# Second layer's attention of an adaLN stack: split operands in every product, output product in the loop, unrolled

## The edit

Every product in this attention reads split operands: q, k, v, the transposed weights, the head's output and the output matrix are each kept as a rounded part and a rest, and a product is three matmuls (rounded by rounded, and the two mixed ones). ScalarE writes the rounded parts and VectorE (for weights GpSimd) the rests. The output product of a head's tile is made in the loop, three steps after its scores, from one head's slice of the output matrix, and is added to x at once, scaled by the tile's root mean square; its gate is multiplied into the output matrix by GpSimd. The projections stand in the first four steps of a head. The mix of the two maps is one VectorE pass in place of two. All 64 steps are written out, with no hardware loop. The next stage's weights are loaded once the last head's have been split.

```diff
+    HEADS = 2 * GROUPS
...
+    PASSES = ((0, 0), (0, 1), (1, 0))
...
-    PLAN = {3: [(None, "v", 1, 0)], 4: [(None, "v", 2, 0)], 5: [(1, "q", 0, 0)], 6: [(1, "q", 0, 1)],
-            7: [(None, "v", 3, 0)], 8: [(1, "q", 1, 0)], 9: [(1, "q", 1, 1)],
-            10: [(0, "q", 0, 0)], 11: [(0, "q", 0, 1)], 12: [(0, "q", 1, 0)], 13: [(0, "q", 1, 1)],
-            15: [(None, "k", 0, 0), (None, "k", 0, 1)], 16: [(None, "k", 1, 0)], 17: [(None, "v", 0, 0)],
-            18: [(None, "k", 1, 1)]}
-    FIRST = [(None, "k", 0, 0), (0, "q", 0, 0), (None, "k", 0, 1), (0, "q", 0, 1), (0, "q", 1, 0), (0, "q", 1, 1),
-             (None, "k", 1, 0), (None, "v", 0, 0), (None, "k", 1, 1)]
...
+    chunks = [(causal_blocks(u % TILES) + 3) // 4 for u in range(STEPS)]
+    before = [sum(chunks[:u]) for u in range(STEPS + 1)]
+
+    groups = [(0, "k", 0, 0), (0, "q", 0, 0), (0, "k", 0, 1), (0, "q", 0, 1), (0, "v", 0, 0), (0, "v", 1, 0)]
+    banks = [1, 3, 4, 5, 6, 7]
+    groups_at = {}
+    for hd in range(HEADS):
+        g = hd // 2
+        plan = [[(hd, "q", 1, m) for m in range(MAPS)]]
+        if hd % 2 == 0:
+            plan += [[(g, "k", 1, m) for m in range(MAPS)], [(g, "v", c, 0) for c in (2, 3)]]
+        elif g + 1 < GROUPS:
+            plan += [[(g + 1, "v", c, 0) for c in (0, 1)], [(g + 1, "k", 0, m) for m in range(MAPS)]]
+        else:
+            plan += [[], []]
+        plan += [[(hd + 1, "q", 0, m) for m in range(MAPS)] if hd + 1 < HEADS else []]
+        for i, whats in enumerate(plan):
+            groups_at[hd * TILES + i] = range(len(groups), len(groups) + len(whats))
+            groups += whats
+            banks += [1, 3][0:len(whats)]
...
+                        for mh, mw in PASSES:
+                            for kk in range(KT):
+                                last = pe.matmul(bank[:, j * VD:(j + 1) * VD], h_part[mh][:, kk, t:t + P],
+                                                 v_part[mw][:, kk, :], start=(mh + mw + kk == 0),
...
-                    pe.matmul(S[m][:, c:e], q[b][m][:, i * P:i * P + P], k[m][:, c:e], start=True, stop=(e < n))
+                q = q_low[hd % 2][m] if i < 4 else q_top[m]
+                at = i % 4 * P
+                for mq, mk in PASSES:
+                    for c in range(0, n, BANK):
+                        e = min(n, c + BANK)
+                        k = k_low[hd // 2 % 2][m] if c == 0 else k_top[m]
+                        pe.matmul(S[m][:, c:e], q[mq][:, at:at + P], k[mk][:, 0:e - c],
+                                  start=(mq + mk == 0), stop=(mq == 1 and e < n))
...
-                    last = pe.matmul(O, mixed_t[:, t % 2, j, :], v[:, j, :], start=(j == 0), stop=(j == n - 1))
+                    v = values_of(hd // 2, j)
+                    for mp, mv in PASSES:
+                        last = pe.matmul(O, pt[u % 2][mp][:, j, :], v[mv][:, j % 4, :], start=(j + mp + mv == 0),
+                                         stop=(j == n - 1 and mp == 1))
...
+            def out(u):
+                pe.wait_ge(att_kept, u + 1)
+                pe.wait_ge(wo_rest, u // TILES + 1)
+                for ma, mw in PASSES:
+                    for kk in range(KT):
+                        last = pe.matmul(W, att[u % 2][ma][:, kk, :], wo_part[u // TILES % 2][mw][:, kk, :],
+                                         start=(ma + mw + kk == 0), stop=(ma == 1 and kk == KT - 1))
+                last.then_inc(outed, 1)
...
+            for s in range(STEPS + 3):
+                if 0 < s < STEPS:
+                    for m in range(MAPS):
+                        scores(s, m)
+                if 1 <= s < STEPS + 1:
+                    turn(s - 1)
+                if 3 <= s:
+                    turn_out(s - 3)
+                for n in groups_at.get(s, []):
+                    group(n)
+                if 2 <= s < STEPS + 2:
+                    values(s - 2)
+                if 3 <= s:
+                    out(s - 3)
+                if s == STEPS + 1:
+                    pe.wait_ge(turned_kept, before[STEPS])
+                if s >= STEPS + 1:
+                    norm.turn(pe, s - STEPS - 1, T)
...
-            pe.wait_ge(wo_scaled, 2 * GROUPS * KT)
-            pe.wait_ge(turned_kept, NT * GROUPS + 2 + CREDIT)
-            for i in range(TILES):
-                if i >= 2:
-                    pe.wait_ge(added, i - 1)
-                for h in range(2 * GROUPS * KT):
-                    last = pe.matmul(S[i % 2][:, 0:D], att[:, h, i * P:i * P + P], wo[:, h, :],
-                                     start=(h == 0), stop=(h == 2 * GROUPS * KT - 1))
-                last.then_inc(outed, 1)
-                if i >= 1:
-                    norm.turn(pe, i - 1, T)
-            norm.turn(pe, TILES - 1, T)
...
+            def split_q(hd):
+                if hd >= 1:
+                    act.wait_ge(q_loaded[hd % 2], 16 * ((hd + 1) // 2))
+                    act.wait_ge(projected, number[hd - 1, "q", 1, 1] + 1)
+                act.activation(wq[hd % 2][:], wq[hd % 2][:], ACT.Copy, scale=SCALE).then_inc(q_scaled, 1)
+                act.wait_ge(q_scaled, hd + 1)
+                act.activation(q_part[0][:], wq[hd % 2][:, 0:NW], ACT.Copy).then_inc(q_rounded, 1)
...
+            def keep_turned(u):
+                for c in range(chunks[u]):
+                    at = before[u] + c
+                    m = min(4, causal_blocks(u % TILES) - 4 * c)
+                    act.wait_ge(turned, at + 1)
+                    if c == 0 and u >= 2:
+                        act.wait_ge(valued, u - 1)
+                    act.activation(pt[u % 2][0][:, 4 * c:4 * c + m, :],
+                                   T[at % 2][:, 0:m * P].rearrange("p (t d) -> p t d", t=m),
+                                   ACT.Copy).then_inc(turned_high, 1)
...
+            def keep_att(u):
+                act.wait_ge(o_turned, u + 1)
+                if u >= 2:
+                    act.wait_ge(outed, u - 1)
+                act.activation(att[u % 2][0][:], TO.rearrange("p (k n) -> p k n", k=KT), ACT.Copy).then_inc(att_high, 1)
...
+            for s in range(STEPS + 3):
+                if s < STEPS:
+                    exps(s, 0)
+                if 3 <= s:
+                    keep_att(s - 3)
+                if s < STEPS:
+                    exps(s, 1)
+                if s == 0:
+                    for n in range(4, 6):
+                        keep_group(n)
+                if 1 <= s < STEPS + 1:
+                    keep_turned(s - 1)
+                for n in groups_at.get(s, []):
+                    keep_group(n)
+                if 2 <= s < STEPS + 2:
+                    keep_o(s - 2)
+                if s < STEPS:
+                    hd, i = s // TILES, s % TILES
+                    if i == 0 and hd + 1 < HEADS:
+                        split_q(hd + 1)
+                    if i == 5 and hd % 2 == 0 and hd // 2 + 1 < GROUPS:
+                        split_kv(hd // 2 + 1)
+                    if s == 2:
+                        split_wo(0)
+                    if i == 4 and hd + 1 < HEADS:
+                        split_wo(hd + 1)
...
+            def mix(u):
+                n = causal_blocks(u % TILES) * P
+                b = u % 2
+                dve.wait_ge(exped, MAPS * u + 2)
...
+                dve.reciprocal(rinv[:, u % 4, :], rsum[:, b, :]).then_inc(inverted, 1)
+                dve.wait_ge(inverted, u + 1)
+                dve.scalar_tensor_tensor(out=ratio[:, b:b + 1], in0=rinv[:, u % 4, 1:2], scalar=lam[:, 5:6],
+                                         in1=rsum[:, b, 0:1], op0=ALU.mult, op1=ALU.mult).then_inc(lam_step, 1)
+                dve.wait_ge(lam_step, 5 + u + 1)
+                if u >= 2:
+                    dve.wait_ge(turned, before[u - 1])
+                dve.scalar_tensor_tensor(out=mixed[:, b, 0:n], in0=ex[b][1][:, 0:n], scalar=ratio[:, b:b + 1],
+                                         in1=ex[b][0][:, 0:n], op0=ALU.mult, op1=ALU.add).then_inc(mixed_done, 1)
+
+            def keep_turned(u):
+                for c in range(chunks[u]):
+                    at = before[u] + c
+                    m = min(4, causal_blocks(u % TILES) - 4 * c)
+                    dve.wait_ge(turned_high, at + 1)
+                    dve.tensor_tensor(pt[u % 2][1][:, 4 * c:4 * c + m, :],
+                                      T[at % 2][:, 0:m * P].rearrange("p (t d) -> p t d", t=m),
+                                      pt[u % 2][0][:, 4 * c:4 * c + m, :], ALU.subtract).then_inc(turned_kept, 1)
+
+            def keep_att(u):
+                dve.wait_ge(att_high, u + 1)
+                dve.tensor_tensor(att[u % 2][1][:], TO.rearrange("p (k n) -> p k n", k=KT), att[u % 2][0][:],
+                                  ALU.subtract).then_inc(att_kept, 1)
+
+            def add(u):
+                i = u % TILES
+                dve.wait_ge(outed, u + 1)
+                dve.wait_ge(rms_done, u + 1)
+                if u >= TILES:
+                    dve.wait_ge(added, u - TILES + 1)
```

(206 more changed lines are left out.)

480 lines of the change are left out of this document (196 added, 284 removed).

## The program it belongs to

```python
q = q.reshape(B, S, H // 2, 2, D)
k = k.reshape(B, S, KV // 2, 2, D)
v = v.reshape(B, S, KV // 2, 2 * D)
...
def attn_map(qi, ki):
    s = jnp.einsum('bqhd,bkhd->bhqk', qi, ki) * scale
    s = jnp.where(causal, s, neg)
    return jax.nn.softmax(s, axis=-1)
p1 = attn_map(q[:, :, :, 0], k[:, :, :, 0])
p2 = attn_map(q[:, :, :, 1], k[:, :, :, 1])
...
p = p1 - lam * p2
o = jnp.einsum('bhqk,bkhe->bqhe', p, v)
rms = jax.lax.rsqrt(jnp.mean(o * o, axis=-1, keepdims=True) + EPS)
o = o * rms * subln_w
o = o * (1.0 - LAMBDA_INIT)
o = o.reshape(B, S, H * D)
return o @ out_w.T + out_b
```

## Where the time went without the edit

| | us |
|---|---|
| median of 3 runs (1639.12 to 1644.88) | 1639.92 |
| the profiled execution's own time | 1631.46 |
| its span | 1629.8 |
| second layer's attention, first matmul to start of the next stage | 725 to 1207 |
| of it the output products at the end | about 1145 to 1203 |

### Its profile

The page is one execution under the profiler, slowest core; times in us unless marked ns, Lnnn a source line. Parts: engine busy times, 40 slices in busy tenths (PEclk is TensorE's granted clock), DMA queues, the critical chain, the costliest instruction groups (busy, mean ns, idle before and its releaser), DMA issues. The chain is left out here.

```text
span 1629.8 us, 23908 instructions
## 1 busy us (share of the span) xinstructions
PE 1403.1 (86%) x8052; PEld 1115.4 (68%) x8052; DVE 1021.4 (63%) x2272; ACT 679.5 (42%) x1621; POOL 248.0 (15%) x401
## 2 busy tenths in 40 slices
PE   5999999999998819129999999999989899899526
PEld 4899899899896517115777777776877466688215
DVE  3677676776766702356878868787334378743784
ACT  3666565665654103023444443444022255531521
POOL 2211001011001251532111111112000000000000
PEclk8999999999998758559999999999989999989858
DMA  5000000000001318210000000000210200000000
GB/s 191 14 14 21 14 8 21 14 14 14 1 22 40 137 31 280 71 67 15 23 8 17 13 1 23 0 1 0 98 37 22 88 1 2 1 14 1 26 0 26
DMA packets 18235, 56.54 MB, mean 35 GB/s; under 512 B 4058, under 2 KB 7978, under 8 KB 16976
## 3 DMA queue, kind: packets, MB, share of 16 engines
q1 hardware_dynamic: 11984, 47.96, 8.6%
q0 software_dynamic: 3840, 5.14, 1.0%
q10 hardware_dynamic: 2304, 2.10, 0.4%
HBM read 51.10 MB, written 9.44 MB: 37 GB/s over the span
## 5 line engine op out<-in xcount | busy, mean ns | idle before, releaser
L530 PE MATMUL acc<-pt,v 128*128 128x256 f32 (+1 forms) x960 | 140.7, 288 | 1.7 <-DVE att L789 1.7
L1681 ACT ACTIVATE arena<-acc,nmax 128x256 f32<-128x256 f32 (+7 forms) x128 | 94.2, 739 | 107.8 <-DVE nmax L1800 107.3
L1583 PE MATMUL acc<-v,xn 128*128 128x256 f32 x576 | 134.8, 379 | 0.3 <-ACT o L1688 0.3
L181 ACT ACTIVATE ht<-acc,modc 128x128 f32<-128x128 f32 x128 | 49.3, 454 | 200.7 <-PE acc L171 200.0
L500 PE MATMUL acc<-k,q 128*128 128x512 f32 (+3 forms) x576 | 124.6, 343 | 0.0
L530 PEld LDWEIGHTS acc<-pt,v 128*128 128x128 f32 x960 | 121.7, 190 | 2.1 <-DVE att L789 2.1
L1583 PEld LDWEIGHTS acc<-v,xn 128*128 128x128 f32 x576 | 108.1, 190 | 15.8 <-ACT o L1688 0.5
L647 ACT ACTIVATE pt<-acc 128x512 fp32r<-128x512 f32 (+1 forms) x192 | 87.2, 489 | 72.4 <-PE acc L513 70.4
L1553 PE MATMUL acc<-k,wmod 128*128 128x512 f32 (+3 forms) x288 | 107.7, 495 | 4.8 <-ACT arena L1681 2.9
L1800 DVE TENSOR_REDUCE nmax<-acc 128x1 f32<-128x256 f32 (+7 forms) x128 | 94.5, 753 | 27.5 <-PE acc L1554 21.6
L635 ACT ACTIVATE ht<-acc,nmax 128x128 f32<-128x128 f32 (+7 forms) x128 | 95.1, 743 | 38.3 <-DVE nmax L767 35.6
(11 more groups left out here) (352 smaller groups left out, 2963.6 us busy)
## 6 DMA issues: line engine op xcount, KB each, us to landing
wexp<-in_l_wexp SPq DMA_DIRECT2D x16, 768.0 KB, 6.2
wmod<-in_wmod SPq DMA_DIRECT2D x4, 1536.0 KB, 7.5
early<-in_l_wqk SPq DMA_DIRECT2D x14, 257.0 KB, 2.6
arena<-in_arena SPq DMA_DIRECT2D x1, 3072.0 KB, 11.8
arena<-in_arena SPq DMA_DIRECT2D x1, 2310.0 KB, 9.1
arena<-in_l_wo SPq DMA_DIRECT2D x1, 2048.0 KB, 14.1
slots_in<-zero SPq DMA_DIRECT2D x4, 512.0 KB, 13.6
rows<-slots_in ACTq DMA_DIRECT2D x16, 128.0 KB, 3.0
```

What stands on the lines that cost most here:

```text
L530: last = pe.matmul(V[:, at:], v[h % 3][mv][:, j, :], pt[d % 2][mp][:, j, at:], start=(j + mv + mp == 0), stop=(mv == 1 and j == 2 * a + 1))
L1583: last = pe.matmul(O, mixed_t[:, t % 2, j, :], v[:, j, :], start=(j == 0), stop=(j == n - 1))
L1681: act.activation(ex[:, s % 2, m, 0:n], S[m][:, 0:n], ACT.Exp, bias=nmax[:, s % 2, m:m + 1], accum_out=rsum[:, s % 2, m:m + 1]).then_inc(ex ...
```

## Expected

TensorE was taken to set the pace. Split products save it 50 us, less about 4 us at the start, 4 us at the end and small waits: net gain about 42 us, so 1598 us, range 1580 to 1620.

## On the chip

New time over old: 0.9737, so faster.

The changed kernel takes 1600.88 us (median of 4 runs, 1594.83 to 1604.48), the kernel before it, timed beside it, 1642.40 us. The ratio is 0.9737, with a 95% interval from 0.9688 to 0.9785: 41.5 us less.

What follows compares the result with a forecast made beforehand.

Steps and rivals of the forecast that it cites:

- TensorE sets the pace before the change: Attention stage before the change: TensorE busy all 40 us of a loop stretch and 54.68 of 56 us in the end's output products.
- 50 us off TensorE: Sum of TensorE savings from split products over scores, values, output and projections: 50 us.
- scores: Score products of 128 maps, 4.5 blocks on average: 0.36 us less per 1024 keys, 72 times, 26 us saved.
- values: The 288 value products: 434 ns each in float32, 387 ns in split parts, 13 us saved.
- output: The output's 128 products, made from split parts: 6 us saved.
- projections of v: The values' projections, made from split parts: 3 us saved.
- projections of q and k: The first q and k projections, made from split parts: 2 us saved.
- Moving the output product removes no TensorE work: Putting the output product into the loop only moves TensorE's work and removes none.
- A start of 4 us and an end of 4 us: Costs: first rounding and splitting tokens and weights, about 4 us; last tile's values, turn, output and norm, little hidden, 4 us.
- small waits in 64 steps: Loop: small new waits over its 64 steps, listed as a cost without a size.
- VectorE just under TensorE in every step: Loop: VectorE, 34.24 of 40 us busy before, loses a mixing pass, gains subtractions and stays just under TensorE.
- The way to a slower kernel: Chain of maximum, exponential, mix, turn, copies outlasts steps: 0.9 us wait in each of 64, about 1655 us; slower: chance 0.04.

## Afterwards

### Why the prediction was right

Forecast were 1598 us, with a range of 1580 to 1620; measured were 1600.88 us.

**The main cause.** The kernel is faster because products of split parts take less of TensorE, the engine that sets the pace: its busy time in this stage fell by 52.4 us, from 467.1 to 414.7. With every product of the new structure put back to float32 the stage took 494.7 us, 50.9 more than the changed kernel and 12.2 more than before the change, and the whole kernel 1652.1 us against 1642.1 before. Output in the loop, unrolling, the placing of projections and the one-pass mix together gave nothing with float32 products; they did not run one by one, and split products in the old loop did not run. Most of the gain hangs on VectorE as well, which lost one of its two mixing passes: with two passes in the changed kernel the stage took 477.0 us in place of 443.8, and the whole kernel was only 0.5% faster than before. With two passes and TensorE's order mended at the starts of heads it took 460.3 us, so 22 of the 38.6 us can be had without the single pass.

**TensorE sets the pace before the change: right.** Cutting VectorE's first mixing pass to one column, in the old kernel, left the stage at 483.6 us (482.5 before).

**50 us off TensorE: right in sum (52.4), by errors that cancel.** Each kind of matmul can be added up over the stage in both traces, from its start to the next one's, without waits:

| matmuls | forecast saving, us | before / after, us | saving, us |
|---|---|---|---|
| scores | 26 | 128.2 / 110.3 | 18 |
| values | 13 | 124.9 / 108.2 | 17 |
| output | 6 | 55.4 / 49.0 | 6 |
| projections of v | 3 | 27.9 / 23.6 | 4 |
| projections of q and k | 2 | 76.1 / 69.6 | 6 to 7 |
| transposes of weights and output | none | 44.8 / 42.6 | 2 |

The masks and the norm's transposes took about 1 us more.

A value product was priced at 434 ns in float32 and 387 ns in parts. The 288 of them took 434 and 376 ns. The 387 came from one series of three, and the price differs by series: in the changed kernel, behind transposes, a series of three (starting at 882.05 us, the next matmuls at 883.23) takes 393 ns a product and a series of four (887.04 to 888.54) 375; behind projections a series of four (908.09 to 909.52) takes 358. The scores were over-sized by 8 us, the step that missed most: with them alone back in float32, TensorE's busy time rose by 18.3 us. The prediction took the saving of 512-wide products for all keys, and short tiles save less: with an eight-block tile the split scores are 0.66 us shorter, with a one-block tile 0.15 us longer. That a plain float32 product costs four passes of the array is stated in the Trainium skill, "FP8 and Floating Point Precision", section "TensorE Precision Notes"; the trace agrees, with 434 ns for 256 columns against 119 ns for one matmul of parts, 3.6 times as much.

**Moving the output product removes no TensorE work: right.** The output products took 6 us less, which is the saving forecast from their split parts alone. The structure with float32 products was 12.2 us slower than the kernel before, with 11.9 us more busy time of TensorE; about 9 of it are the q and k projections, most of which were split before and all float32 in that run.

**A start of 4 us and an end of 4 us: start right, end wrong.** From the first load to the first matmul TensorE now idles 4.7 us (0.4 before), until GpSimd has written the rests of weights. The end adds no idle time: from 1159.00 to 1180.08 us TensorE idles 6.5 us, and from 1140.00 to 1207.35 us before the change 6.6 us. What was missed is the loop: 13.1 us idle against 4.3. The prediction named small waits in 64 steps there and gave them no size. The 8 us allowed stand against 13.7 measured.

**VectorE just under TensorE in every step: wrong in the first step of each later head,** where TensorE waited 1.1 to 1.3 us for the mix and copies of an eight-block tile. With the projections put ahead of that turn the stage was 4.6 us shorter.

**The way to a slower kernel.** The prediction saw it in a chain through VectorE that outlasts a step, at 0.9 us in each of 64 steps. That did not happen, but it was the real danger: one more VectorE pass takes back 33.2 of the 38.6 us, 0.5 us a step. The prediction counted the lost pass only as an item that offsets the new subtractions; it was worth 33 us in this order of TensorE's work, and 21 with the projections put first.

The median moved by 41.5 us (35 to 51 by the interval), with 42 forecast, and the stage by 38.6. The closeness to 42 is partly luck: the scores were forecast 8 us too high, values, projections and transposes together some 12 too low, and the waits 6 too low (8 against 13.7).

### What to carry to other kernels

When the bounding engine is made faster by a tenth, look at the next engine's reserve first: with TensorE busy for 467 us, taking 17.5 us of mixing off VectorE gained nothing; with TensorE at 415 us, putting 28.5 us back cost 33 us. Run a restructured kernel once with the old kind of products too: that run tells what the structure gives from what the price of the products gives. Where short steps follow long ones, put work that waits for nothing ahead of the work that waits for the long step's result.

### What was not expected of the hardware

In the changed kernel with two mixing passes, TensorE waited 2.1 us at each of seven head starts. Behind four of these waits the granted clock fell, behind three it stayed at 1.00. TensorE's busy time was 14.7 us longer for the same matmuls, about 8 of it by the clock, by an estimate from stretches of 4 us. Waits of up to 1.3 us at the same places left the clock at 1.00. The kernel before the change waits 2.08 us at the end of its loop with the clock at 1.00 behind it; with its first mixing pass cut to one column it has the same wait there, and the clock of the 4 us behind is 0.62. So the length of the wait alone does not decide it.

Split parts are not faster for every width: three matmuls of parts over 128 columns took longer than one float32 product (scores of a one-block tile 0.70 against 0.55 us), over 512 columns less.

The runs of one kernel spread by 10 us and more, and the traces show such differences before this stage, in the first layer's experts, which the change doesn't touch. From 600 to 720 us the granted clock is 0.64 in the trace before the change and 0.56 in the one after:

```profile
600.00:720.00 120.00, 57.01 (x360) 44.92 (x360) 41.27 (x110) 19.59 (x54) 46.95 (x56) 0.64 0.38 127
```

```profile
600.00:720.00 120.00, 71.95 (x356) 59.43 (x356) 33.28 (x88) 18.00 (x50) 43.42 (x51) 0.56 0.39 126
```

The attention stage then starts at 724.9 and 736.3 us. In the other traces it starts between 730.1 and 740.2 us, later where that clock is lower (0.60 or 0.61 at 730 to 731 us, 0.54 to 0.56 at 737 to 740 us). Nearly the same matmuls were busy 57.0 and 71.9 us. So differences of a few microseconds in this kernel are better read from the stage than from the whole time. These are eight traces that agree, and no run that changes the clock alone. What decides which clock the experts get stays open.
